# Graph network with four LSTM passes and masked attention: paired gate banks, batch-innermost aggregation, the row shift as a product column, and new engine orders

### What does this kernel compute?

```python
# x [128 batches, 128 nodes, 128 features], adj [128, 128]
h = relu(einsum('ts,bsh->bth', adj, x @ Wg0 + bg0))
h = relu(einsum('ts,bsh->bth', adj, h @ Wg1 + bg1))
for p in (1, 2, 3, 4):               # LSTM over windows of p nodes
    nw = T // p
    last = lstm_last(Wih[p-1], Whh[p-1], bih[p-1], bhh[p-1],
                     h[:, :nw*p].reshape(B*nw, p, H))     # gates i, f, g, o
    h = h.at[:, arange(nw)*p + p-1].set(last.reshape(B, nw, H))
x = layernorm(x + h)
Q, K, V = x @ Wq + bq, x @ Wk + bk, x @ Wv + bv
s = Q K^T / sqrt(H) + adj * alpha, and -1e9 where adj == 0
refined = softmax(s) @ V @ Wo + bo + x
delta = gamma * (adj @ refined - refined)
x = layernorm(x + refined + delta * (adj.sum(1) > 0))
```

### What does the change do?

Steps whose two gates fit a bank (passes 2 and 4, 256 columns a gate) put two gates in one bank. The products with the rounded operand (`IH`, `HH`) and with the remainder (`IL`, `HL`) become jobs of their own. The second aggregation writes PSUM with the batch innermost, as the state is stored. The row shift of the scores is a 129th column of the value product, taken into the bias of the exponential (`rb`). All attention groups mix the probabilities, and the residual product `RES` is a job ahead of `OUT`. Attention has eight groups of two. All `LO` splits are VectorE's, GpSimd keeps the weight remainders and the powers. The weight blocks of pass 2 are loaded ahead of the last two feature parts. All orders are new.

```diff
-GATE_STAGES = ("Gi", "Gf", "Gg", "Go")
+GATE_STAGES = ("Gi", "Gg", "Go", "Gf")
-ATTEND = [(0, 2), (2, 4), (4, 6), (6, 8), (8, 10), (10, 12), (12, 14), (14, 15), (15, 16)]
+ATTEND = [(0, 2), (2, 4), (4, 6), (6, 8), (8, 10), (10, 12), (12, 14), (14, 16)]
 PE_ORDER = """
-XW:0 XW:1 AGG1:0 XW:2 XW:3 HW:0 AGG1:1 AGG1:2 AGG2:0 HW:1 HW:2 IH:0 AGG2:1 AGG2:2 AGG1:3 IH:1 HW:3 IH:4 IH:2 AGG2:3
+XW:0 XW:1 AGG1:0 AGG1:1 HW:0 HW:1 XW:2 XW:3 AGG2:1 AGG1:2 IH:1 AGG2:0 HW:2 IL:1 AGG1:3 AGG2:2 IH:0 MT:0 IL:0 IH:2 HW:3
...
 ACT_ORDER = """
-whi:0 g1:0 whi:1 whi:2 whi:3 whi:4 g1:1 whi:5 g1:2 whi:6 h2:0 Gi:0 Gg:0 Go:0 h2:1 TC:0 h2:2 g1:3 Gi:1 Gg:1 Go:1 Gi:4
+g1:0 g1:1 whi:1 whi:0 h2:1 whi:4 whi:3 g1:2 whi:2 h2:0 whi:6 whi:5 Gi:1 Gg:1 h2:2 g1:3 Go:1 TC:1 Gg:0 Gi:0 TC:0 Go:0
...
 POOL_ORDER = """
-wlo:0 wlo:1 wlo:2 wlo:4 wlo:3 wlo:6 wlo:5 LO:0 LO:1 LO:4 LO:5 LO:3 LO:8 LO:7 LO:10 LO:9 LO:12 LO:13 LO:15 LO:14 LO:16
-LO:18 LO:17 LO:20 LO:24 rs1:0 rs1:1 rs1:3 rp:1 rs1:2 rp:3 mr:1 rp:2 mr:3 xb:1 rs1:4 mr:2 pr:1 rs1:6 rs1:8 rs1:7 xb:2
-xb:3 rp:6 rs1:5 nm1:8 mr:6 rp:5 rp:8 rs2:1 nm2:1 mr:8 mr:5 rs2:0 xb:4 rs2:2 nm2:2 pr:7 rs2:3 nm2:3 rs2:4 rs2:6 rs2:5
-rs2:7 rs2:8
+wlo:0 wlo:1 wlo:4 wlo:3 wlo:5 wlo:6 wlo:2 rs1:3 rs1:1 rs1:0 rs1:2 rs1:4 rs1:5 rs1:7 rs1:6 rs2:3 rs2:2 rs2:0 rs2:5
+rs2:1 rs2:7 rs2:4 rs2:6
+def banks_of(step):
+    gates = gates_of(step)
+    p, c, _ = LSTM[step]
+    a, b = WINDOWS[p][c]
+    paired = 2 * (b - a) * (T // p) <= 512
+    return [gates[i:i + 2] for i in range(0, len(gates), 2)] if paired else [(gate,) for gate in gates]
-N_WARM = 5
+N_WARM = 8
...
+            load_weights(ih_loaded, raw_ih, wih_t, 2, 1)
+            load_weights(hh_loaded, raw_hh, whh_t, 2, 2)
+            load_xT(3)
+            load_xT(4)
...
-                        return act.activation(by_position(dst, GRAPH[n]).rearrange("h t b -> h b t"),
-                                              by_batch(side(product, n)), ACT.Relu)
+                        return act.activation(by_position(dst, GRAPH[n]), by_strided_batch(side(product, n), GRAPH[n]),
+                                              ACT.Relu)
...
-                act.wait_ge(done[GATE_PRODUCTS[gate]], nth(GATE_PRODUCTS[gate], n))
+                last = gates_with(n, gate)[-1]
+                act.wait_ge(done[GATE_PRODUCTS[last]], nth(GATE_PRODUCTS[last], n))
...
+                if stage == "rb":
+                    for b in range(*group):
+                        row_shift = value[:, b * 130 + 128:b * 130 + 129]
+                        ins = ts(exp_bias[:, b:b + 1], neg_max[:, b:b + 1], row_shift, row_shift,
+                                 ALU.subtract, ALU.add)
...
-                    return per_batch(dst, GRAPH[n], projected2, lambda b: const["adjT"])
+                    for b in range(*GRAPH[n]):
+                        ins = mm(by_strided_batch(dst, GRAPH[n])[:, :, b - GRAPH[n][0]], bat(projected2, b),
+                                 const["adjT"], True, True)
...
+            def rounded_products(k, w, rounded, opening):
+                for gates in ((GI, GG), *((gate,) for gate in gates_of(k)[2:])):
+                    for gate in gates:
+                        first = opening and gate == gates_with(k, gate)[0]
+                        if first and gate != GI:
+                            bank_free(GATE_STAGES[gate], k)
+                        hi, lo = weights(k, gate, w)
+                        mm(gate_psum(k, gate), hi, rounded, first, False)
+                        mm(gate_psum(k, gate), lo, rounded, False, False)
+            def rest_products(k, w, rest, closing):
+                for gate in gates_of(k):
+                    ins = mm(gate_psum(k, gate), weights(k, gate, w)[0], rest, False,
+                             closing and gate == gates_with(k, gate)[-1])
+                    if closing:
+                        ins.then_inc(done[GATE_PRODUCTS[gate]], 1)
```

More of the change, by code:

```diff
@@ L22 @@
 SCALE = float(D) ** -0.5
-GI, GF, GG, GO = range(4)
-GATE_STAGES = ("Gi", "Gf", "Gg", "Go")
-GATE_PRODUCTS = ("Pi", "Pf", "Pg", "Po")
+GI, GG, GO, GF = range(4)
+GATE_STAGES = ("Gi", "Gg", "Go", "Gf")
+GATE_PRODUCTS = ("Pi", "Pg", "Po", "Pf")
+TORCH_GATES = (0, 2, 3, 1)
 FIRST = ("bg0", "adjT")
@@ L121, in first_step @@
     return LSTM[step][2] == 0
+def banks_of(step):
[4 more added lines that the diff above has]
+    return [gates[i:i + 2] for i in range(0, len(gates), 2)] if paired else [(gate,) for gate in gates]
 BANK_USES = []
 for name, n in jobs(PE_ORDER):
-    BANK_USES += [(GATE_STAGES[gate], n) for gate in gates_of(n)] if name == "IH" else [(name, n)] * (name != "HH")
-    if name == "HH" or name == "IH" and first_step(n):
+    if name == "IH":
+        BANK_USES += [(GATE_STAGES[gates[0]], n) for gates in banks_of(n)]
+    elif name not in ("IL", "HH", "HL", "OUT"):
+        BANK_USES.append((name, n))
+    if name == "HL" or name == "IL" and first_step(n):
         for gate in gates_of(n):
             TURNS.setdefault(GATE_PRODUCTS[gate], []).append(n)
-BANKS = [7, 6, 7, 5, 6, 7, 5, 6, 7, 5, 6, 0, 1, 2, 6, 1, 2, 3, 4, 5, 1, 7, 0, 6, 2, 3, 4, 6, 5, 7, 1, 0, 2, 4, 3, 6,
[5 rows of a table removed]
+BANKS = [0, 1, 2, 3, 4, 5, 6, 7, 0, 1, 2, 3, 5, 6, 4, 7, 0, 1, 6, 4, 2, 3, 7, 5, 0, 6, 1, 0, 4, 5, 2, 7, 3, 6, 1,
[4 rows of a table added]
 N_BANKS = 8
-N_WARM = 5
+N_WARM = 8
 def parts_of(stage):
     return [f"{stage}_{engine}" for engine in SHARED[stage]] if stage in SHARED else [stage]
-READ_BY = {"Gi": "Gi", "Gf": "Gf", "Gg": "Gg", "Go": "Go", "FOLD": "fold", "MT": "mt", "OB": "ob",
+READ_BY = {"FOLD": "fold", "MT": "mt", "OB": "ob",
            "XW": "z1", "AGG1": "g1", "HW": "z2", "AGG2": "l2", "LNT": "y1", "XT": "xt", "KQ": "kq", "VAL": "va",
-           "SCORE": "sc", "AT": "at", "AV": "rf", "MA": "ma", "OUT": "y2"}
-STEPS = ("zeros", "half", "bsum", "gb0", "rowsum", "parent", "keep", "diag", "mask0", "mask1", "centred", "root")
+           "SCORE": "sc", "MA": "ma", "RES": "y2"}
+STEPS = ("zeros", "half", "bsum", "gb0", "rowsum", "parent", "keep", "diag", "mask0", "root")
 def is_split(step):
@@ L286, in side, with gates_with, by_strided_batch, value_of @@
         def side(stage, n):
-            if stage in ("FOLD", "MT", "OB"):
+            if stage in ("FOLD", "MT", "OB", "VAL"):
                 return bank[bank_of[stage, n]]
+            if stage == "OUT":
+                stage = "RES"
             a, b = (GRAPH if stage in ("XW", "AGG1", "HW", "AGG2") else ATTEND)[n]
             return bank[bank_of[stage, n]][:, 0:(b - a) * 128]
+        def gates_with(k, gate):
+            return next(gates for gates in banks_of(k) if gate in gates)
         def gate_psum(k, gate):
-            return packed(bank[bank_of[GATE_STAGES[gate], k]], k, 0)
-        def stages_of(n):
-            return [stage for stage in ("mr", "rf") if n in TURNS.get(stage, ())]
+            gates = gates_with(k, gate)
+            p, c, _ = LSTM[k]
+            a, b = WINDOWS[p][c]
+            return packed(bank[bank_of[GATE_STAGES[gates[0]], k]], k, gates.index(gate) * (b - a) * (T // p))
+        def by_strided_batch(tile, group):
+            return tile[:, 0:(group[1] - group[0]) * 128].rearrange("p (t b) -> p t b", b=group[1] - group[0])
+        def value_of(b):
+            return value[:, b * 130:b * 130 + 128]
         def on_act(rs, g):
@@ L406, in load_xT @@
                 sp.dma_start(weight_xT_sb[:, part], weight_x_t[:, part]).then_inc(xT_loaded[i], 16)
-            for i in range(3):
-                load_xT(i)
+            load_xT(0)
+            load_xT(1)
+            load_xT(2)
             sp.dma_start(second_sb[:], second).then_inc(second_loaded, 16)
@@ L412, in _ @@
             load_weights(ih_loaded, raw_ih, wih_t, 1, 1)
[L413 to L417, removed]
+            load_weights(ih_loaded, raw_ih, wih_t, 2, 1)
+            load_weights(hh_loaded, raw_hh, whh_t, 2, 2)
+            load_xT(3)
+            load_xT(4)
+            load_weights(ih_loaded, raw_ih, wih_t, 3, 1)
+            load_weights(hh_loaded, raw_hh, whh_t, 3, 2)
+            load_weights(ih_loaded, raw_ih, wih_t, 4, 1)
+            load_weights(hh_loaded, raw_hh, whh_t, 4, 2)
             sp.dma_start(third_sb[:], third).then_inc(third_loaded, 16)
@@ L430, in _ @@
             tt = pool.tensor_tensor
-            centred, roots = [0], [0]
+            roots = [0]
             pool.memset(neg_half[:], -0.5).then_inc(done["half"], 1)
@@ L511, in run @@
                     return copy(parts[0][:, a:b], raw[:, a:b])
-                if stage in ("xt", "va", "ma", "at"):
-                    product, dst = {"xt": ("XT", x1T), "va": ("VAL", value), "ma": ("MA", mixed_probT),
-                                    "at": ("AT", attnT)}[stage]
+                if stage == "va":
+                    act.wait_ge(done["VAL"], nth("VAL", n))
+                    a, b = ATTEND[n]
+                    return copy(value[:, a * 130:b * 130].rearrange("p (b t) -> p b t", t=130)[:, :, 0:129],
```

(121 more changed lines are left out.)

221 lines of the change are left out of this document (86 added, 135 removed), and 9 rows, old and new, of the table BANKS.

### What did one profiled run look like?

One profiled execution on the slowest core, in us unless ns is written; L12 is line 12 of the kernel. 1 busy time (PEld: TensorE's weight loads), 2 busy tenths in 40 slices (PEclk: granted clock), 3 DMA queues, 4 the chain that ended last, 5 costly groups with the idle time before them and its releaser, 6 DMA issues.

```text
span 130.3 us, 2398 instructions; the slowest of 8 cores (128.7 to 130.3 us)
## 1 busy us (share of the span) xinstructions
PE 114.2 (88%) x792; PEld 104.4 (80%) x792; DVE 100.4 (77%) x318; ACT 86.5 (66%) x236; POOL 55.2 (42%) x78
## 2 busy tenths in 40 slices
PE   6779759979999999989999998997958999799940
PEld 1679658959999989969999897997846988689930
DVE  0054125398999999989569778678999999999992
ACT  3025282996999848839194855749278899698760
POOL 0007487030610725230603411020178799788981
PEclk9999976999999999999999999999999999999995
DMA  3999993000000000000000000000000000011123
GB/s 69 234 292 203 258 338 125 0 0 0 0 8 3 0 0 0 0 0 5 0 0 0 5 0 0 0 0 0 5 0 0 5 3 0 0 44 40 44 81 121
DMA packets 3756, 6.13 MB, mean 47 GB/s; under 512 B 544, under 2 KB 2208, under 8 KB 3616
## 3 DMA queue, kind: packets, MB, share of 16 engines
q1 hardware_dynamic: 3600, 5.85, 15.7%
q10 hardware_dynamic: 144, 0.13, 0.3%
HBM read 4.93 MB, written 1.05 MB: 46 GB/s over the span
## 4 chain that ended last, share of the span: by engine, by line
DVE 39%; PE 29%; ACT 11%; DMA 8%; SPq 5%; POOL 4%; issue 2%; POOLq 0%; ACTq 0%
PE bank L733 27%; DMA x<-wih_t 8%; ACT gate L570 6%; DVE gate L653 4%; DVE state_hi L675 3%; DVE final L675 3%; DVE x L389 3%; ACT gate L557 3%; POOL rstd L475 3%; SPq L400 3%; DVE fresh L675 3%; DVE cell L667 3%; DVE state_lo L645 3%; DVE gate L657 2%; DVE cell L662 2%; DVE stats L377 2%
## 5 line engine op out<-in xcount | busy, mean ns | idle before, releaser
L570 ACT ACTIVATE gate<-bank,gate_bias 128x256 f32<-128x256 f32 (+2 forms) x92 | 40.9, 519 | 11.4 <-PE bank L733 11.2
L733 PE MATMUL bank<-state_hi,wih_hi 128*128 128x256 f32 (+2 forms) x92 | 28.5, 317 | 0.7 <-ACT gate L570 0.5
L733 PE MATMUL bank<-state_hi,wih_lo 128*128 128x256 f32 (+2 forms) x92 | 27.7, 309 | 0.0
L733 PE MATMUL bank<-state_lo,wih_hi 128*128 128x256 f32 (+2 forms) x92 | 24.2, 309 | 0.0
L357 POOL TENSOR_TENSOR state_lo<-final,state_hi 128x512 fp32r<-128x512 f32 (+2 forms) x8 | 9.3, 1167 | 28.3 <-DVE final L675 28.3
L557 ACT ACTIVATE gate<-cell 128x256 f32<-128x256 f32 (+2 forms) x26 | 12.2, 470 | 12.2 <-DVE cell L667 10.4
L357 POOL TENSOR_TENSOR hidden_lo<-fresh,hidden_hi 128x256 fp32r<-128x256 f32 (+1 forms) x10 | 9.0, 896 | 26.1 <-DVE fresh L675 26.1
L733 PEld LDWEIGHTS bank<-state_hi,wih_hi 128*128 128x128 f32 x92 | 17.7, 192 | 1.6 <-ACT gate L570 1.2
L733 PEld LDWEIGHTS bank<-state_hi,wih_lo 128*128 128x128 f32 x92 | 17.6, 191 | 0.4
L733 PEld LDWEIGHTS bank<-state_lo,wih_hi 128*128 128x128 f32 x92 | 16.0, 189 | 1.0 <-issue 0.2
L733 PE MATMUL bank<-hidden_hi,whh_hi 128*128 128x256 f32 (+1 forms) x56 | 16.1, 296 | 0.0
(11 more groups left out here) (115 smaller groups left out, 270.6 us busy)
## 6 DMA issues: line engine op xcount, KB each, us to landing
x<-wih_t SPq DMA_DIRECT2D x4, 256.0 KB, 7.7
x_sb<-x SPq DMA_DIRECT2D x1, 1024.0 KB, 11.8
out<-y SPq DMA_DIRECT2D x7, 128.0 KB, 1.9
weight_xT_sb<-weight_x_t SPq DMA_DIRECT2D x3, 256.0 KB, 6.2
mixed_probT<-whh_t SPq DMA_DIRECT2D x3, 256.0 KB, 9.0
third_sb<-third SPq DMA_DIRECT2D x1, 640.0 KB, 10.8
weight_xT_sb<-weight_x_t SPq DMA_DIRECT2D x1, 192.0 KB, 3.6
first_sb<-first ACTq DMA_DIRECT2D x1, 128.0 KB, 3.8
```

What stands on the lines that cost most here:

```text
L570: act.activation(gate_tile(n, gate), gate_psum(n, gate), ACT.Tanh, bias=gate_bias[:, w:w + 1], scale=(1.0 if gate == GG else 0.5) * (1.0 i ...
L733: return nc.tensor.matmul(dst, lhsT, rhs, start=start, stop=stop)
```

### How long did it take before?

| what | value |
|---|---|
| median of 3 runs | 131.08 us (130.92 to 131.24) |
| span of the profiled execution, slowest core | 130.3 us |
| TensorE matmul busy | 114.2 us (88%) |
| VectorE busy | 100.4 us (77%) |
| ScalarE busy | 86.5 us (66%) |
| GpSimd busy | 55.2 us (42%) |
| chain that ended last | DVE 39%, PE 29%, ACT 11%, DMA 8% |

### What was expected?

Bounds: the wait for the second aggregation in the head, VectorE in the recurrence's first half and attention, TensorE in the second half. The sum -5 + 2 - 4 + 0.5 = -6.5 us gave 124.5 us, range 118.5 to 129.5.

### Faster or slower?

Faster: a run takes 3.0% less time than it did.

| | before | after |
|---|---|---|
| median of the timed runs | 131.16 us | 127.38 us |
| span of the profiled execution, slowest core | 130.3 us | 125.6 us |
| TensorE matmul busy | 114.2 us | 112.7 us |
| VectorE busy | 100.4 us | 99.5 us |
| ScalarE busy | 86.5 us | 80.3 us |

The ratio of the times is 0.970, 95% interval 0.965 to 0.975. The chain that ended last was VectorE's for 39% and TensorE's for 29% before; it is TensorE's for 73% and VectorE's for 9% now.

The account below looks back on a forecast made before the run.

Parts of the forecast that it names:

- The head: Before the first recurrent product: early evictions ahead of the weights bring that product to about 15 us, 5 us gained.
- the transfer order: In the head: later feature parts land behind two weight blocks; allowed for, with no size given.
- The first half of the recurrence: VectorE, nearly always busy there, takes half of the splits, less the cheaper evictions: about 2 us more work, 2 us longer.
- The second half: Second half of the recurrence: TensorE has the longer work and waits less, 4 us less, an estimate.
- The shorter split: Second half of the recurrence: remainder splits at 0.42 us each on VectorE help TensorE wait less, within the 4 us.
- The attention tail: Attention at the end, VectorE's too: 1 us more work against a GpSimd chain that is gone, 0.5 us longer net.
- 1 us of added work: Attention tail on VectorE: fourteen more 128-column pieces and sixteen column operations, less four 256-column additions, counted as 1 us more.
- The way to the other side: VectorE limits throughout, 7.6 us of splits and 3 us of tail on the path: near 135 us; chance of slower 0.11.

### Why the prediction had the direction right, and which steps missed

The kernel became 3.8 us faster (131.16 to 127.38 us), where 6.5 us faster was forecast. The main cause is the earlier start of the recurrence: on the median core the first recurrent product moved from 19.67 to 15.84 us and the span from 129.25 to 124.95 us, while the recurrence took 74.98 us before and 75.31 us after. Two runs show that an earlier start is carried to the end. With the old head put back alone, the changed kernel started its recurrence 5.86 us later, took the same 75.1 us for it and ended 6.15 us later (134.13 us timed). With one line of the old kernel's ScalarE order changed alone, its recurrence started 2.33 us earlier, took 75.4 us and ended 2.15 us earlier (129.74 and 130.50 us timed).

The equal length of the recurrence is a balance. On the median core TensorE idled 1.8 us less in it up to the hand-over to attention, and 1.4 us more at the hand-over. There the clock fell too, and one feature job of the graph layers, eight products (1.06 us), moved from ahead of the first recurrent product to behind it. With the eighteen remainder splits put back on GpSimd alone, the recurrence took 78.4 us and the kernel 131.19 us, so the gain needs the moved splits as well.

- **The head, forecast at 5 us.** The mechanism was right: ScalarE rounded weights as they landed, ahead of an eviction that was ready, and the recurrence waited for that eviction. The size was 3.8 us, with the first product at 16.64 us on the slowest core instead of about 15. The term that was too small is the transfer order, which the prediction allowed for without a number: TensorE's list has the last two feature parts ahead of the aggregation that is needed, and they now wait behind two weight blocks, until 12.92 us, with TensorE idle for 1.44 us. Without that wait the first product would have come at about 15.2 us, an estimate (16.64 less 1.44); no run moved the transfers alone. In the old kernel the early evictions on ScalarE bring 2.3 us on their own; in the changed one the batch-innermost layout brings about 0.8 us (with the old layout put back alone, the start was 0.78 us later).
- **The first half of the recurrence, forecast 2 us longer because VectorE gets more work.** From the first recurrent product to the first product of pass 3 the median core took 28.4 us before and 29.8 us after. Sign and size came out by luck, for the mechanism did not: VectorE's busy time in this half rose by 0.7 us only (25.5 to 26.2 us), TensorE's idle time fell from 0.95 to 0.06 us, and with the eighteen splits taken off VectorE again the half took 30.8 us, not less. What fills it is TensorE's own work. The new order puts the feature job, eight recurrent products of pass 2 and the folding of attention's weights ahead of that mark, about 2.8 us more, an estimate from the spacing of the recorded products.
- **The second half, forecast 4 us shorter because TensorE waits less. This step failed.** From the first product of pass 3 to the last recurrent product the median core took 46.6 us before and 45.4 us after, 1.2 us less, while about 1.9 us of products had moved ahead of the mark (an estimate as above). The forecast was more than there was to take: TensorE idled for 2.4 us in this half before, half of it at the hand-over. Up to the hand-over the idle time did fall, from 1.2 to 0.3 us. The shorter split does what was said: with the eighteen splits back on GpSimd alone this half took 47.5 us. The Trainium skill, in "GPSIMD Engine Reference", section 4.1, puts a two-input elementwise operation at about twice VectorE's time on GpSimd; this case agrees, with 804 ns against 422 ns for the same split. The hand-over at the end of pass 4 took the gain back and was not in the sum. The twelve input products of the last step, which filled TensorE's wait there before, are done earlier in the new order. TensorE is busy for only 1.44 of 4 us between 85 and 89 us, and then, on the slowest core, runs the last step of twelve products at a granted clock of 0.51, the lower of its two levels, 1.2 GHz. With ten idle products in its waits the clock was 1.00 and the recurrence 0.9 us shorter.
- **What the paired banks and the separate remainder products bring** was not tried alone. The changed recurrence with GpSimd's splits is 3.4 us longer than the old one with GpSimd's splits. By the traces 2.4 us of that are lost at the hand-over (4.2 us beyond the products' usual spacing, against 1.8 us before), and about 1 us is the moved feature job. Both are estimates from the spacing of the products, and they leave next to nothing for the banks to have gained or cost.
- **The clock.** The low clock stood behind a wait of TensorE in both places: 0.51 behind the hand-over, 0.66 where a reordered head let TensorE run dry. The Trainium skill, in "TensorE: Matmul & The Clock Gate", section "What's actually happening", says that the throttled state is the default and that activity lifts it. The traces fit this: with idle products all eight cores ran the last step at 1.00, without them one of eight did. It is not shown that the idle products alone decide it, since in two other runs with the same hand-over and no idle products six and five of the eight cores kept 1.00.
- **The attention tail, forecast 0.5 us longer because VectorE takes on work.** It took 33.76 us before and 33.46 us after. GpSimd's part in it is about halved (busy for 8.00 of 10 us late in it before, 4.16 after). VectorE's did not grow: from the last recurrent product to the end it was busy for 31.2 us before and 30.3 us after. The forecast's 1 us of added work had no room for the sixteen column operations: the pieces less the additions are 1.1 us already, and the sixteen took 263 ns each. What offset them is that other operations became shorter; the normalisation of a 128x128 piece fell from 485 to 337 ns.
- **The way to the other side**, VectorE as the limit throughout, did not come. The eighteen splits cost VectorE 8.9 us and not 7.6 us, as half of them are larger than the one that was priced. Yet its busy time in the recurrence was 64.1 us before and 64.3 us after, and still 64.7 us when they were put back on GpSimd alone: while GpSimd makes the splits, other operations of VectorE take longer. The same 128x256 gate product took 622 ns before, 421 ns after and 584 ns with the splits back. So in the changed kernel a split left to GpSimd costs VectorE about as much as making it itself, which the prediction did not price.

### What carries over to other kernels?

Where a long dependent stage keeps its length, as here, its start is worth its time at the end: look for an engine's list that puts a job that waits for a transfer ahead of one that is ready. Move the whole chain behind the first job as well; the old kernel with a head that only made the first product sooner became 2.9% slower. Check a forecast of "TensorE waits less" stage by stage against the idle time that the trace shows there, which is all that can be taken, and look at what filled a wait before its jobs are moved. Before work is left on a second engine to spare the first, compare the first engine's operations with and without it beside them.

### What did the runs show of the hardware that was not expected?

The batch-innermost layout cost the matmuls nothing that shows: the group of all aggregation products averages 275 ns before and 276 ns after, though half of them now write every fourth column of a bank, while the two evictions fell from 1102 to 601 ns and from 1145 to 688 ns. VectorE's operations took longer while GpSimd made the splits: moving eighteen of them to GpSimd, and nothing else, raised the 128x256 gate product from 421 to 584 ns, and VectorE's busy time in the recurrence did not fall (64.3 to 64.7 us). With ten products of zeros, whose result nobody reads, 2.5 us of TensorE time in its two waits, the last step ran at a clock of 1.00 on all eight cores and the recurrence was 0.9 us shorter; the timed gain of 0.8 us is not clear of the noise.
